# Node degrees turned into columns beside the first half of a projection

## The diff under test

`strays("strays0")` now runs ahead of `project(0)` and keeps its destinations in `work` in place of the second one-hot buffer. In `project(0)` each step from the seventh on carries the degree matmuls of two tiles behind its projection matmuls, into two spare columns of the same bank, and ScalarE copies the two columns to `dinv`. The last 12 tiles follow at the end, behind the last counts. TensorE's program for `project(0)` is written out and not looped. `degrees` keeps the addition, the reciprocal and the square root.

```diff
+    def in_order(self, stages, tiles, ring):
+        for k in range(tiles + max(lag for lag, _ in stages)):
+            for lag, stage in stages:
+                if 0 <= k - lag < tiles:
+                    stage(k - lag, (k - lag) % ring, (k - lag) // ring)
...
-        RX = 8
+        RX, LATE = 8, 6
+        assert 2 * LATE >= LAG + 6
...
             @block.tensor
             def _(pe):
+                def degree(out, tile):
+                    return nc.tensor.matmul(out, self.aggT[0:1, ds(tile * P, P)], self.ones[0:1, 0:1], start=True,
+                                            stop=True)
...
                     if not isinstance(n, int) or n > 1:
                         pe.wait_ge(s["h1"], n - 1)
+                    if not part and (not isinstance(n, int) or n > 1):
+                        pe.wait_ge(s["deg"], n - 1)
                     for k in range(2):
                         mm = nc.tensor.matmul(hbank[par][0:P, 0:F], xnT[par][:, k, :], self.gW1[:, k, :],
                                               start=(k == 0), stop=(k == 1))
+                    if not part and live(n, LATE, NT):
+                        for b in range(2):
+                            mm = degree(hbank[par][0:P, F + b:F + b + 1], (n - LATE) * 2 + b)
                     mm.then_inc(s["h"], 1)
 
-                self.pipeline(pe, ([] if part else [(0, counts)]) + [(1, turned), (2, h1)], NT, RX)
+                if part:
+                    self.pipeline(pe, [(1, turned), (2, h1)], NT, RX)
+                else:
+                    self.in_order([(0, counts), (1, turned), (2, h1)], NT, RX)
                 if not part:
                     for n in tails:
                         counts(n, n % 2, n // 2)
+                    pe.wait_ge(s["added"], self.NW + 1)
+                    pe.wait_ge(s["deg"], NT)
+                    pe.wait_ge(s["h1"], NT)
+                    for b in range(2 * LATE):
+                        mm = degree(hbank[0][0:P, b:b + 1], (NT - LATE) * 2 + b)
+                    mm.then_inc(s["h"], 1)
 
             @block.scalar
...
                     act.wait_ge(s["h"], n + 1)
+                    if live(n, LATE, NT):
+                        nc.scalar.activation(self.dinv[:, ds((n - LATE) * 2, 2)], hbank[par][0:P, F:F + 2],
+                                             ACT.Copy).then_inc(s["deg"], 1)
+                    else:
+                        act.sem_inc(s["deg"], 1)
...
                 act.wait_ge(s["h1"], NT)
+                if not part:
+                    act.wait_ge(s["h"], NT + 1)
+                    nc.scalar.activation(self.dinv[:, (NT - LATE) * 2:NT * 2], hbank[0][0:P, 0:2 * LATE],
+                                         ACT.Copy).then_inc(s["deg"], 1)
+                    act.wait_ge(s["deg"], NT + 1)
...
     def degrees(self):
-        turned, made = self.sem("degrees_turned"), self.sem("dinv_made")
-        out = self.bank[4][0:P, 0:NT]
-
-        with nc.Block() as block:
-            @block.tensor
-            def _(pe):
-                for n in range(NT):
-                    mm = nc.tensor.matmul(out[:, n:n + 1], self.aggT[0:1, n * P:(n + 1) * P], self.ones[0:1, 0:1],
-                                          start=True, stop=True)
-                mm.then_inc(turned, 1)
-
+        made = self.sem("dinv_made")
+
+        with self.nc.Block() as block:
...
             @block.vector
             def _(dve):
-                dve.wait_ge(turned, 1)
-                nc.vector.tensor_scalar(self.dinv[:, :], out, 1.0, None, ALU.add).then_inc(made, 1)
+                nc.vector.tensor_scalar(self.dinv[:, :], self.dinv[:, :], 1.0, None, ALU.add).then_inc(made, 1)
...
-        hot_flat, dst = (self.onehot[b][:, :, :].rearrange("p a b -> p (a b)") for b in range(2))
+        hot_flat, dst = self.onehot[0][:, :, :].rearrange("p a b -> p (a b)"), self.work
...
+        k.strays("strays0", None)
         k.project(0)
-        k.strays("strays0", None)
         k.degrees()
```

More of the change, by code:

```diff
@@ L425, in project @@
             "stats", "var", "ln", "rstd", "scaled", "shift", "kept", "xn", "xn_turned", "xnT", "h", "h1", "hot", "counted",
-            "added", "cleared", "early")}
-        RX = 8
+            "added", "cleared", "early", "deg")}
+        RX, LATE = 8, 6
+        assert 2 * LATE >= LAG + 6
         x_in = [self.sem(f"p1_{part}_x_in{b}") for b in range(RX // 2)]
```

## The program it belongs to

```python
xn = layernorm(x)
s, d = concatenate([src, loop]), concatenate([dst, loop])
deg = segment_sum(ones_like(d), d, num_segments=12500)
dinv = where(deg > 0, rsqrt(deg), 0)
h = xn @ W1                                   # 256 -> 128
out = segment_sum(h[s] * (dinv[s] * dinv[d])[:, None], d) + b1
...                                           # relu, second layer, mixer, experts
```

## Baseline

| | |
|---|---|
| time, median of 3 executions | 5299.28 us (5293.9 to 5303.74) |
| the profiled execution | 5303.89 us |
| its span | 5302.2 us |
| PE busy | 3710.0 us (70%), 20512 instructions |
| DVE busy | 1866.0 us (35%) |
| ACT busy | 1458.5 us (28%) |
| POOL busy | 3814.1 us (72%) |
| mean granted TensorE clock | 0.743 |

### Its profile

One profiled execution on the slowest core, in us unless ns is written; L12 is line 12 of the kernel. 1 busy time (PEld: TensorE's weight loads), 2 busy tenths in 40 slices (PEclk: granted clock), 3 DMA queues, 4 the chain that ended last, 5 costly groups with the idle time before them and its releaser, 6 DMA issues.

```text
span 5302.2 us, 67838 instructions
## 1 busy us (share of the span) xinstructions
PE 3710.0 (70%) x20512; PEld 3200.1 (60%) x20512; DVE 1866.0 (35%) x5406; ACT 1458.5 (28%) x3646; POOL 3814.1 (72%) x4456
## 2 busy tenths in 40 slices
PE   5767787666666666665677764588668768877883
PEld 4656776555555555554556543387658767766773
DVE  7542232444444444442444321123112312312343
ACT  2251111222222222221222100044224324424231
POOL 2147777777777777776777777777777777776677
PEclk8858888666666666666676655599869878878997
DMA  3153333333323232323233223366546646656676
GB/s 91 45 154 101 109 102 91 86 87 87 88 86 90 85 90 84 90 86 104 81 87 94 83 73 92 111 184 191 168 124 193 189 142 184 195 147 192 173 198 171
DMA packets 490706, 639.91 MB, mean 121 GB/s; under 512 B 130760, under 2 KB 400431, under 8 KB 489999
## 3 DMA queue, kind: packets, MB, share of 16 engines
q1 hardware_dynamic: 332684, 365.92, 23.0%
q0 software_dynamic: 157696, 269.98, 18.7%
HBM read 470.37 MB, written 164.69 MB: 120 GB/s over the span
## 4 chain that ended last, share of the span: by engine, by line
POOL 32%; issue 10%; PE 7%; DMA 1%; DVE 1%; ACT 1%; SPq 0%; DVEq 0%; POOLq 0%; ACTq 0%
POOL gathered_rows L711 26%; POOL expert_in_rows L1727 4%; PE bank L1851 3%; PE bank L1836 3%; POOL onehot L1996 1%; ACT aggT L1887 0%; DMA gathered_rows<-g_table,idx 0%; PE bank L730 0%; POOL held L706 0%; DVE aggT L1921 0%; SPq L85 0%; DMA work<-xm_rows 0%; ACT L1887 0%; PE bank L1867 0%; DMA onehot<-expert_out_rows,slots 0%
## 5 line engine op out<-in xcount | busy, mean ns | idle before, releaser
L711 POOL DMA_INDIRECT gathered_rows<-g_table,idx x3328 | 3169.0, 952 | 982.1 <-issue 959.3
L730 PE MATMUL bank<-onehot,gathered_rows 128*128 128x80 f32 x6656 | 1573.0, 346 | 1235.6 <-DMA gathered_rows<-g_table,idx 1210.8
L730 PEld LDWEIGHTS bank<-onehot,gathered_rows 128*128 128x128 f32 x6656 | 1268.7, 245 | 1591.9 <-DMA gathered_rows<-g_table,idx 1047.1
L775 DVE TENSOR_TENSOR aggT<-aggT,bank 128x80 f32 x416 | 98.9, 238 | 1207.6 <-PE bank L730 1190.5
L1836 PE MATMUL bank<-nodes,aggT 128*125 x1920 | 484.0, 396 | 19.7 <-DVE aggT L1921 15.6
L1836 PEld LDWEIGHTS bank<-nodes,aggT 128*125 128x125 f32 x1920 | 357.2, 197 | 73.3 <-issue 27.8
L1887 ACT ACTIVATE aggT<-bank,work 128x125 f32<-128x125 f32 x960 | 271.5, 369 | 370.1 <-PE bank L1851 368.3
L752 DVE TENSOR_TENSOR onehot<-bank,dstT 128x1280 f32<-128x1280 f32 x208 | 308.4, 1483 | 0.4 <-issue 0.4
L1851 PE MATMUL bank<-work,aggT 128*128 128x125 f32 x1920 | 275.9, 304 | 46.0 <-ACT aggT L1887 44.6
L1851 PE MATMUL bank<-work,nodes 128*128 128x125 f32 x1920 | 279.4, 307 | 36.6 <-ACT aggT L1887 36.6
L1851 PEld LDWEIGHTS bank<-work,aggT 128*128 128x128 f32 x1920 | 264.3, 218 | 53.5 <-issue 50.5
(11 more groups left out here) (195 smaller groups left out, 4865.9 us busy)
## 6 DMA issues: line engine op xcount, KB each, us to landing
gathered_rows<-g_table,idx POOLq DMA_INDIRECT x3328, 2.5
aggT<-in_ffn_W SPq DMA_DIRECT2D x97, 512.0 KB
nodes<-in_ffn_W SPq DMA_DIRECT2D x88, 512.0 KB
expert_in_rows<-zeros SPq DMA_DIRECT2D x120, 250.0 KB
work<-expert_in_rows SPq DMA_DIRECT2D x120, 224.0 KB
expert_out_rows<-aggT SPq DMA_DIRECT2D x120, 224.0 KB
xnT_tiles<-gathered_rows SPq DMA_DIRECT2D x100, 125.0 KB, 2.1
more<-xnT_tiles SPq DMA_DIRECT2D x100, 125.0 KB
```

The lines of the kernel that those rows point to most:

```text
L711: nc.gpsimd.indirect_dma_start(self.rows[:, k, :], None, table, bass.IndirectOffsetOnAxis(ap=idx[par][:, e:e + 1], axis=0)).then_inc(got[k ...
L730: mm = nc.tensor.matmul(window[w][:, 0:SPAN], self.rows[:, k, :], onehot[par][:, e, :], start=(e % WIN == 0), stop=(e % WIN == WIN - 1))
```

## Expected

VectorE was taken to pace the projection's first half, lone degree passes the stretch behind it, GpSimd gathers the aggregation. 42.1 - 2 - 4 - 0.8 = 35.3, rounded to 36; 5299.3 - 36 = 5263 us, range 5248 to 5280.

## On the chip

Faster: a run takes 0.64% less time than it did.

| | before | after |
|---|---|---|
| time, median of 6 executions each | 5303.65 us (5293.9 to 5305.38) | 5268.28 us (5264.28 to 5269.55) |
| ratio, 95% interval | | 0.9936 (0.9924 to 0.9947) |
| the profiled execution, its span | 5303.89 us, 5302.2 us | 5264.84 us, 5263.0 us |
| mean granted TensorE clock | 0.743 | 0.744 |

The account below looks back on a forecast made before the run.

Parts of the forecast that it names:

- The main cause: Behind the projection's first half: 200 one-row matmul passes, overlapped by nothing, leave the path, 42.1 us removed.
- That VectorE sets the pace and would not notice: First half of the projection: VectorE, busy 34.36 of 40 us, sets the pace and should not notice the extra passes.
- What was allowed for the steps: Projection steps with four added passes each: 0 to 0.1 us a step, 2 us over 44 steps.
- The estimate of a pass at the full clock: Passes moved into the projection: half the measured 0.21 us each, so 0.42 us for four a step.
- The tail: 24 passes added at the end: 2.5 us at full clock, 5 at half, say 3.5.
- The end of the phase: After the passes: a copy and a handshake, 0.5 us, and 0.8 us more of the square root's uncovered table load.
- The loop's turns: TensorE's program in the projection: turns it loses, for which the saving of 35.3 us was rounded to 36.
- The branch moved: The reordered block with the branch costs what it did before.
- The way to the other side: Projection: one-row passes or unrolled program halve TensorE's clock, costing 88 us, ending near 5350 us; chance of slower 0.04.

## Afterwards

### Why the prediction was right, and which of its terms were off

**The main cause.** Two hundred one-row matmul passes, which stood alone on the chip for 42.1 us behind the projection's first half, were for the most part put into time that TensorE spent waiting for VectorE: 176 of them now go with the projection and 24 are left behind, which take 5.2 us. Shown by taking back the hiding alone: with all passes issued at the end of the phase, and every other part of the change kept, the kernel took 5303.95 us, which is the kernel before (5303.62 us) and 35.7 us above the changed one (5268.28 us). Predicted were 5263 us, 5248 to 5280.

**That VectorE sets the pace and would not notice: right.** In 40 us of the projection it was busy for 34.4 us before and 34.5 after, while TensorE went from 27.6 to 33.3. With every pass beside the projection issued twice the kernel took 5268.9 us, 0.6 us more; issued three times, 5279.3 us, 11.0 us more. TensorE's own work in a step, read back to back from the run with each pass issued three times, is 2.07 us without the passes, and the step that VectorE sets is 3.29 us. There is room for some ten passes of 0.12 us, and the change puts four there. From VectorE's first addition to its 200th, the last of the steps, it is 160.3 us with no pass in the steps, with four and with eight, and 167.4 with twelve.

**What was allowed for the steps: over-sized.** The prediction allowed 2 us, and the projection came out 1.2 us shorter instead. Two things lie in that. The steps are 2.0 us shorter than before the change (162.3 us between the same additions), and they are so without any pass in them, so this comes from another part of the change and was not forecast; which part is open. And the last three groups of passes stand ahead of the last counts, where VectorE has nothing else to do: from the 200th addition to the next it is 3.1 us, and 2.4 with all passes at the end, so these cost 0.7 us.

**The estimate of a pass at the full clock: nearly.** Half of 0.21 us was expected; four take 0.52 us, 0.13 each, and twelve in a row 0.116 each. As it was hidden, the error cost nothing.

**The tail: under-sized.** 24 passes were put at 3.5 us, between the full and the half clock. They took 5.2 us, 0.217 each, all at the half level (0.50): the granted clock was 1.00 until 216 us and 0.50 from 218 us on.

**The end of the phase: under-sized.** The prediction put a copy and a handshake at 0.5 us and the square root's table load, which nothing covers any more, at 0.8. From the last pass to the next phase's start it was 2.9 us before and 4.6 after, 1.7 us more. The table load runs from 224.46 to 225.74 us, and the addition beside it needs 0.21, so 1.07 us of it lie open; the other part, from the last pass to the start of the load, is 0.72 us (from 223.74). The Trainium skill ("ScalarE: Activation LUTs", What ACT_TABLE_LOAD costs) gives about 1283 ns for the load; the trace has 1283. It adds a drain of about 1380 ns to each switch, for 2.66 us in all; here ScalarE's copy ends 0.45 us ahead of the load and the square root starts at 225.76 us, 0.02 us behind it, so no wait of that length was seen.

**The loop's turns: wrong.** 0.7 us were added to the saving because TensorE no longer loops. With all passes at the end, the projection took 172.7 us written out and 172.6 us looped: the loop of an engine that waits for another cost nothing here.

**The branch moved: right.** The branch for stray edges was to cost the same ahead of the projection as behind it. It costs 1.8 us ahead of the projection and gives 1.8 back behind it.

**The way to the other side did not come in the changed kernel.** One-row passes and the unrolled program were to pull TensorE's clock to the half level inside the projection. It stayed at 1.00 from 62 to 200 us with four, eight and twelve passes a step. It did come with eight and twelve at the projection's end, behind the last step's counts: the clock was down to 0.50 at 214 us with eight and at 222 us with twelve, in both while TensorE was busy without a gap. The changed kernel passed that place at 1.00. The misses cancelled in part: of the 36 us forecast, 1.7 were lost on the tail, 0.4 at the phase's end and 0.7 for the loop, and 3.2 were gained in the steps (2 us allowed, 1.2 us shorter instead), which makes 36.4. That the forecast came so close is in part luck: 2.0 us of shorter steps, which the passes have no part in, were not forecast and made up for most of the 2.8 us lost. The traces have 36.5 and the medians 35.4.

### What to carry to other kernels

A short phase that keeps one engine busy alone is worth nearly its full length if that engine waits for another in the phase ahead and the data arrive in order; only the part whose inputs come last has to stay behind. At the end of the phase ahead, where the other engine runs out of work, the moved work is no longer hidden (0.7 us here). Size the room by a back-to-back step of the engine that is to take the work (here 2.07 us of 3.29), not by its busy share, and issue the work twice or three times to see where the room ends. When work leaves a phase, look for what it had covered: here a table load of 1.28 us came out into the open.

### What the runs showed of the hardware

TensorE's granted clock went to the half level while the engine had no idle time. In the kernel that issues each pass beside the projection three times, the window view reads (two windows of back-to-back work):

```profile
core 0: us, PE busy (x) PEld busy (x) DVE busy (x) ACT busy (x) POOL busy (x), PEclk, DMA share, GB/s
218.00:220.00 2.00, 2.00 (x19) 1.86 (x18) 0.66 (x3) 0.72 (x3) 0.00 (x0) 1.00 0.18 64
222.00:224.00 2.00, 2.00 (x11) 2.00 (x10) 0.00 (x0) 0.00 (x0) 0.00 (x0) 0.50 0.01 2
```

It was busy for all of both windows, the 2 us between them and the 18 us ahead, and the clock fell from 1.00 to 0.50, the 1.2 GHz level of the two, between them. In the second window it ran one-row passes: twelve in 2.52 us, against 1.46 us at the full clock. It rose again in the window from 228 to 230 us (0.83), behind the last counting matmuls, and the first of the 24 passes behind them ran at the full clock again (1.00 from 230 to 232 us; all 24 took 3.41 us). With each pass beside the projection issued twice the clock fell the same way, from 0.93 in the window from 212 to 214 us to 0.50 in the next, both with TensorE busy throughout. Nor did 42 us of such passes without a pause raise it, in the kernel before (granted clock 0.51) and in the one that had them all at the end (0.50). The clock then stayed at 0.50 for 105 us of the second half of the projection, in the kernel before as after, with TensorE busy for 77 of them (here after the change):

```profile
239.00:344.00 105.00, 77.28 (x296) 60.37 (x296) 48.15 (x197) 65.57 (x196) 37.24 (x200) 0.50 0.60 172
```

The Trainium skill ("TensorE: Matmul & The Clock Gate", What's actually happening) says that the throttled state is the default and that activity releases it. The two levels agree with this trace; but TensorE, which the profile shows as busy without a gap, was granted the half level here. What in those stretches kept the clock down was not tried. For the size of such a change it matters: a pass cost 0.12 us at the full clock, amid the projection's other matmuls, and 0.21 us at the half level, in a phase of its own.
